# A mixture-of-experts tower: gate and sort moved ahead of the shared units, and at most two indirect DMAs in flight

**Profile.** The page is one execution under the profiler, slowest core; times in us unless marked ns, Lnnn a source line. Parts: engine busy times, 40 slices in busy tenths (PEclk is TensorE's granted clock), DMA queues, the critical chain, the costliest instruction groups (busy, mean ns, idle before and its releaser), DMA issues.

```text
span 507.9 us, 7360 instructions
## 1 busy us (share of the span) xinstructions
PE 390.9 (77%) x2561; PEld 320.0 (63%) x2561; DVE 183.1 (36%) x564; ACT 208.5 (41%) x423; POOL 194.7 (38%) x254
## 2 busy tenths in 40 slices
PE   0779998999499663999699996888797798787600
PEld 0548666666377553877498696777686687686500
DVE  0661858486840343425861121111121111121146
ACT  2641849473353143667232342332242342242243
POOL 6050263634210025400001546656656656656600
PEclk9995999999759795999978997989898798998955
DMA  8950349400215102110210233334344333444176
GB/s 216 254 173 3 85 117 297 156 1 3 93 59 174 56 1 54 43 34 0 96 47 5 48 140 136 140 119 152 137 133 137 131 135 138 137 128 137 68 206 179
DMA packets 35240, 55.43 MB, mean 109 GB/s; under 512 B 5431, under 2 KB 20397, under 8 KB 35209
## 3 DMA queue, kind: packets, MB, share of 16 engines
q1 hardware_dynamic: 30185, 46.25, 28.5%
q0 software_dynamic: 4480, 8.46, 6.7%
q10 hardware_dynamic: 544, 0.33, 0.3%
HBM read 28.63 MB, written 7.46 MB: 71 GB/s over the span
## 4 chain that ended last, share of the span: by engine, by line
PE 36%; issue 28%; DVE 9%; POOL 6%; POOLq 6%; DMA 6%; another core or an unknown queue 4%; ACT 2%; DVEq 1%; SPq 1%; ACTq 0%
PE bank L1481 12%; PE bank L1459 11%; PE bank L1469 4%; DVE dT L822 3%; DMA Xc<-in_x 2%; DMA out<-osb 2%; PE bank L1440 2%; PE bank L1439 2%; PE bank L1441 2%; PE bank L1504 2%; POOLq L598 1%; POOL QT L566 1%; POOLq L548 1%; POOL rstd L544 1%
## 5 line engine op out<-in xcount | busy, mean ns | idle before, releaser
L1481 PE MATMUL bank<-wbb,gf 128*128 128x128 f32 x512 | 72.5, 302 | 27.6 <-issue 27.6
L765 ACT ACTIVATE gf<-bank,wba 128x256 f32<-128x256 f32 x128 | 55.5, 474 | 93.2 <-PE bank L1459 45.0
L610 POOL DMA_INDIRECT xg<-yd,take x64 | 62.5, 977 | 78.9 <-DVE give L1143 59.7
L1481 PEld LDWEIGHTS bank<-wbb,gf 128*128 128x128 f32 x512 | 68.7, 216 | 30.3 <-issue 30.3
L617 POOL DMA_INDIRECT rd<-og,give x64 | 63.4, 990 | 61.1 <-DVE og L1155 45.8
L1459 PE MATMUL bank<-x,wba 128*128 128x256 f32 x256 | 65.4, 401 | 6.2 <-DVE x L1149 3.4
L1459 PEld LDWEIGHTS bank<-x,wba 128*128 128x128 f32 x256 | 49.8, 204 | 14.9 <-DVE x L1149 4.2
L765 ACT ACTIVATE gf<-bank,vcol 128x392 f32<-128x392 f32 x64 | 34.1, 589 | 53.8 <-PE bank L1441 34.1
L1155 DVE TENSOR_TENSOR og<-bank,wbb 128x256 f32<-128x256 f32 x32 | 13.6, 424 | 95.1 <-remote 52.6
L1469 PE MATMUL bank<-gf,ws 128*128 128x392 f32 x128 | 45.1, 495 | 0.0
L1149 DVE COPY x<-bank 128x256 f32<-128x256 f32 x32 | 13.5, 423 | 68.7 <-remote 27.8
(11 more groups left out here) (242 smaller groups left out, 638.4 us busy)
## 6 DMA issues: line engine op xcount, KB each, us to landing
wbb<-stb SPq DMA_DIRECT2D x32, 320.0 KB
Xc<-in_x SPq DMA_DIRECT2D x12, 784.0 KB, 6.8
wba<-sta SPq DMA_DIRECT2D x32, 258.0 KB
rk<-rd SPq DMA_DIRECT2D x16, 196.0 KB
Tt<-kpad SPq DMA_DIRECT2D x8, 300.1 KB
raw<-in_L_ffn_rw SPq DMA_DIRECT2D x1, 2048.0 KB, 10.2
yd<-ym SPq DMA_DIRECT2D x8, 196.0 KB
out<-osb SPq DMA_DIRECT2D x8, 196.0 KB
```

The costliest lines, as they stand in the source:

```text
L610: G.indirect_dma_start(out=xg[i % AHEAD][:, t, :], out_offset=None, in_=yd[:, :], in_offset=bass.IndirectOffsetOnAxis(ap=take[:, at:at + 1 ...
L765: nc.scalar.activation(gf[q % 2][:, o, 0:width(q)], bank[o][:, 0:width(q)], ACT.Gelu, bias=bias1(n, o)).then_inc(act_done, 1)
L1481: last = MM(bank[7][:, D * t:D * (t + 1)], gf[q % 2][:, o, 128 * t:128 * (t + 1)], wbb[i % WB][:, o * D:(o + 1) * D], start=o == 0, stop=o ...
```

**Timings so far.**

- median of 3 runs (lowest to highest): 509.81 us (509.23 to 515.73)
- the profiled execution: its time, its span: 509.81 us, 507.9 us
- busy: TensorE matmul / VectorE / ScalarE / GpSimd: 390.9 / 183.1 / 208.5 / 194.7 us
- 128 indirect DMA issues on GpSimd (64 gathers, 64 scatters): 62.5 + 63.4 us
- mean granted TensorE clock: 0.88 of full speed

**Computes.**

```python
h = patch_embed(x)                 # 64 images x 49 patches = 3136 tokens, D = 128
h = h + s4_convolution(layernorm(h))
t = layernorm(h).reshape(-1, D)    # the stage of the change begins here
hs = gelu(einsum('td,nfd->ntf', t, sw1) + sb1)        # 2 shared experts, F = 512
shared = einsum('ntf,ndf->td', hs, sw2) + sb2.sum(0)
probs = softmax(t @ gate_w.T + gate_b)                # 8 routed experts
top_v, top_i = top_k(probs, 2)
cw = zeros_like(probs).at[arange(T)[:, None], top_i].add(top_v)
hr = gelu(einsum('td,efd->etf', t, rw1) + rb1)
oe = einsum('etf,efd->etd', hr, rw2) + rb2
out = h + shared + einsum('etd,te->td', oe, cw)
```

**Change tried.** The gates of all eight groups, the choice of experts and the sort come first. Six shared units instead of twelve stand ahead of the blocks, and a shared unit follows every third block. The softmax is moved behind the choice, which is made on the logits; the ranks inside an expert come from a running sum on VectorE and two accumulating matmuls. The two weight tables are one, so a block has one weight copy. Each indirect DMA has a semaphore of its own, and GpSimd waits for an earlier one to land before it issues the next. A token's two result rows stand side by side, so a group is read back by one DMA instead of two.

```diff
-LEAD = 12
-EVERY = 6
+LEAD = 6
+EVERY = 3
...
             def load_weights(i):
                 e = sp_.value_load(ownint[0:1, i:i + 1], min_val=0, max_val=E - 1)
                 if i >= WB:
-                    sp_.wait_ge(act_done, FO * (AT[NSH + i - WB] + 1))
-                sp_.dma_start(wba[i % WB][:, :], sta[:, bass.ds(e, 1), :].rearrange("p e f -> p (e f)")).then_inc(ld_wa[i % WB], 16)
-                if i >= WB:
                     sp_.wait_ge(og_ready, i - WB + 1)
-                sp_.dma_start(wbb[i % WB][:, :], stb[:, bass.ds(e, 1), :].rearrange("p e f -> p (e f)")).then_inc(ld_wb[i % WB], 16)
+                sp_.dma_start(wb[i % WB][:, :], tab[:, bass.ds(e, 1), :].rearrange("p e f -> p (e f)")).then_inc(ld_w[i % WB], 16)
...
# GpSimd
-            for i in range(AHEAD):
-                gather(i)
-            for i in range(NB):
-                if i + AHEAD < NB:
-                    gather(i + AHEAD)
-                scatter(i)
+            def gather_landed(i, t):
+                pool.wait_ge(gathered[i % AHEAD][t], 16 * (i // AHEAD + 1))
+
+            def scatter_landed(i, t):
+                pool.wait_ge(scattered[i % 2][t], 16 * (i // 2 + 1))
+            for i in range(AHEAD):
                 for t in range(TILES_OF):
+                    if i >= 1:
+                        gather_landed(i - 1, t)
+                    gather(i, t)
+            for i in range(NB):
+                for t in range(TILES_OF):
+                    if i + AHEAD < NB:
+                        if t == 0:
+                            pool.wait_ge(tin_done, i + 1)
+                        if i == 0:
+                            gather_landed(AHEAD - 1, t)
+                        else:
+                            scatter_landed(i - 1, t)
+                        gather(i + AHEAD, t)
                 pool.wait_ge(og_ready, i + 1)
                 for t in range(TILES_OF):
+                    if i + AHEAD < NB:
+                        gather_landed(i + AHEAD, t)
+                    elif i >= 1:
+                        scatter_landed(i - 1, t)
+                    scatter(i, t)
...
# VectorE
             norm(7)
             low_y(0)
+            choose()
+            low_y(1)
             for q in range(NU):
...
+                if q == 0:
                     sort_places()
                     one_hots(0)
                     one_hots(1)
-                if q == S_HOT + 2:
+                if q == S_TURN - 1:
                     one_hots(2)
                     one_hots(3)
+                if q == S_TURN:
                     slot_tokens()
+                if q == S_TURN + 1:
+                    shares()
...
# TensorE
-            transpose_y(0)
-            gate(0)
+            for c in range(NG):
+                transpose_y(c)
+                if c >= 1:
+                    gate(c - 1)
+            gate(NG - 1)
             pe.wait_ge(w_hi, 2 * NX)
             pe.wait_ge(w_lo, NS)
             up(0)
...
+                if q == 0:
+                    count_places()
```

More of the change, by code:

```diff
@@ L66 @@
 NSH = NG * NS
-RA = FO + F
-RB = FO * D + D
+RW = FO + F + FO * D + D
 NJ = NPAIR * 2
@@ L83 @@
 NU = len(ORDER)
[L84 to L87, removed]
+S_EXP = 2
+S_TURN = 3
 V_BPATCH, V_GAMMA, V_BETA, V_RB2 = 0, 1, 2, 3
@@ L163, in tower @@
         ws1 = place("ws1", [D, NS, 2, F], "w", F32R)
-        sta = place("sta", [128, E, RA], "w")
+        tab = place("tab", [128, E, RW], "w")
         ws2 = place("ws2", [128, NS, FO * D], "w")
-        stb = place("stb", [128, E, RB], "w")
-        wba = [place(f"wba{i}", [128, RA], "w") for i in range(WB)]
-        wbb = [place(f"wbb{i}", [128, RB], "w") for i in range(WB)]
+        wb = [place(f"wb{i}", [128, RW], "w") for i in range(WB)]
         rbb = place("rbb", [128, E, D], "w")
+        colf = place("colf", [PAIR, 128], "w")
+        pidf = place("pidf", [128, 1], "w")
+        step256 = place("step256", [PAIR, NCNT], "w")
+        nothing = place("nothing", [PAIR, E], "w")
+        idf = place("idf", [PAIR, NPAIR], "w")
+        dump = place("dump", [128, NQ], "w")
+        allone = place("allone", [PAIR, PAIR], "w", BF16)
+        keep = place("keep", [PAIR, E, NPAIR + 1], "w")
+        rowof = place("rowof", [PAIR, 128, JG], "w", F16)
         assert end["w"] <= base + SA, (end["w"] - base, SA)
@@ L174, in tower @@
         yh = place("yh", [D, T], "y", F32R)
+        region("yf", end["y"], 0)
         yl = place("yl", [D, T], "y", F32R)
+        yf = place("yf", [D, T], "yf")
         rk_end = end["y"]
-        y32 = [place(f"y32{i}", [D, GT], "y") for i in range(2)]
         acc = place("acc", [D, GT], "y")
-        lg, pr, eq, rank = (place(n, [PAIR, NPAIR, E], "y") for n in ("lg", "pr", "eq", "rank"))
-        hot = [place(f"hot{i}", [PAIR, NPAIR, E], "y") for i in range(2)]
+        lg, pr, eq, tie = (place(n, [PAIR, NPAIR, E], "y") for n in ("lg", "pr", "eq", "tie"))
+        hots = place("hots", [PAIR, 2, NPAIR, E], "y")
+        tops = place("tops", [PAIR, 2, NPAIR], "y")
         red = place("red", [PAIR, NPAIR], "y")
-        cwk = [place(f"cwk{i}", [PAIR, NPAIR], "y") for i in range(2)]
+        cwk = place("cwk", [PAIR, 2, NPAIR], "y")
         sel = place("sel", [PAIR, E, NPAIR], "y", BF16)
+        cum = place("cum", [PAIR, E, NPAIR + 1], "y", BF16)
+        run = place("run", [PAIR, E, NPAIR + 1], "y")
+        ranks = place("ranks", [PAIR, E, NPAIR], "y")
         low = place("low", [PAIR, PAIR], "y", BF16)
-        allone = place("allone", [PAIR, PAIR], "y", BF16)
-        upto = place("upto", [PAIR, E * NPAIR], "y")
         cnt = place("cnt", [PAIR, E], "y")
@@ L219, in tower @@
         og = [place(f"og{i}", [128, TILES_OF, D], "x") for i in range(2)]
-        rowof = place("rowof", [PAIR, 128, JG], "x", F16)
+        ymx = [place(f"ymx{i}", [PAIR, GP, D], "x") for i in range(4)]
         assert end["x"] <= end["u"] + SH, (end["x"], end["u"])
@@ L245, in tower @@
         Av = [place(f"Av{i}", [PAIR, NQ, JG], "g", F16) for i in range(2)]
-        ym = [place(f"ym{i}", [PAIR, GP, D], "g") for i in range(4)]
-        first = place("first", [PAIR, E, NPAIR], "g")
+        ym = [place(f"ymg{i}", [PAIR, GP, D], "g") for i in range(4)]
+        ym = [(ym if c % 2 == 0 else ymx)[c // 2] for c in range(NG)]
         more = place("more", [PAIR, E, NCNT], "g")
@@ L253, in tower @@
         u = place("u", [PAIR, NPAIR, D], "u")
-        rk = [place(f"rk{i}", [PAIR, 2, GP, D], "rk") for i in range(RKS)]
+        rk = [place(f"rk{i}", [PAIR, GP, 2, D], "rk") for i in range(RKS)]
         scl = [place(f"scl{i}", [PAIR, GP, D], "rk") for i in range(2)]
@@ L300, in tower @@
         ld_toep = [sem(f"ld_toep{i}") for i in range(HB)]
[L301 to L304, removed]
+        ld_w = [sem(f"ld_w{i}") for i in range(WB)]
+        gathered = [[sem(f"gathered{i}_{t}") for t in range(TILES_OF)] for i in range(AHEAD)]
+        scattered = [[sem(f"scattered{i}_{t}") for t in range(TILES_OF)] for i in range(2)]
         ld_r = [sem(f"ld_r{i}") for i in range(RKS)]
         st_zero, st_k, st_out = sem("st_zero"), sem("st_k"), [sem(f"st_out{i}") for i in range(2)]
-        st_y = [sem(f"st_y{i}") for i in range(4)]
+        st_y = sem("st_y")
         lsrep_ready, par_T, ls_T, vec_T = sem("lsrep_ready"), sem("par_T"), sem("ls_T"), sem("vec_T")
@@ L374, in rows, with y32 @@
             return v.unsqueeze(0)
+        def y32(c):
+            return yf[:, tokens(c)]
         def over_l(v, k):
@@ L485, in load_routed @@
                     for i in range(2):
-                        sp_.wait_ge(scattered[i], 16 * TILES_OF * (NB // 2))
+                        for t in range(TILES_OF):
+                            sp_.wait_ge(scattered[i][t], 16 * (NB // 2))
                 if c >= RKS:
                     sp_.wait_ge(out_ready, c - RKS + 1)
-                for k in range(2):
-                    part = rd[T * k + GT * c:T * k + GT * (c + 1), :].rearrange("(p i) d -> i p d", p=GP)
-                    sp_.dma_start(rk[c % RKS][:, k, :, :], part).then_inc(ld_r[c % RKS], 16)
+                part = rd[0:2 * T, :].rearrange("(i p k) d -> i p k d", p=NPAIR, k=2)[:, GP * c:GP * (c + 1), :, :]
+                sp_.dma_start(rk[c % RKS][:, :, :, :], part).then_inc(ld_r[c % RKS], 16)
             def store(c):
@@ L576, in _ @@
                     inv_std(0, 2 * GP).then_inc(rstd_ready[0], 1)
[L578 to L589, removed]
@@ L591, in _ @@
-            G = nc.gpsimd
[L592 to L595, removed]
+            G = nc.gpsimd
+            pool.wait_ge(conv_done, 1)
+            G.iota(colf[:, :], [[1, 128]], base=0, channel_multiplier=0, allow_small_or_imprecise_dtypes=True)
+            G.iota(pidf[:, :], [[0, 1]], base=0, channel_multiplier=1, allow_small_or_imprecise_dtypes=True)
@@ new lines, in _ @@
+            G.iota(step256[:, :], [[BLK, NCNT]], base=0, channel_multiplier=0, allow_small_or_imprecise_dtypes=True)
```

(202 more changed lines are left out.)

87 lines of the change are left out of this document (23 added, 64 removed).

**After the run.** The kernel now needs 2.5% less time.

Measured together, twelve runs each, the kernel went from 511.93 to 500.78 us in the median; the ratio is 0.9747, 95% interval 0.9705 to 0.979. The forecast was 479 us, range 458 to 500: the direction was right, but the kernel gained 11 us, about a third of the 31 forecast, and its median lies 0.8 us above the range. The profiled execution after took 493.75 us (span 491.9) and is the fastest of its twelve, so its parts add up to less than the median. The executions of one kernel differ by some 10 us (493.75 to 507.08 after the change), so a pace per block that is read from one profiled execution is uncertain by about 0.3 us.

What follows compares the result with a forecast made beforehand. Gate and sort, then the routed blocks (GpSimd's issue about 163 us, TensorE about 168) were taken as bounds: indices at 250, 205 for the stretch and 25 of tail sum to 480 us; predicted 479, range 458 to 500.

Steps and rivals of the forecast that it cites:

- the 205 us for the stretch from the first gather to the last landing: Routed stretch of 32 blocks: 205 us in all forecast, with some unexplained stalls gone and waits for landings replacing them.
- Indices near 250 us, 26 us earlier: Gate and sort: gates done near 206 us, 27 us earlier, then the same 43 us of sort, indices near 250.
- Some unexplained stalls go: Routed stretch: some of VectorE's 52.6 us in ten stalls, up to 7.5 us each with releaser unnamed, would go.
- Landing is later behind the weight copies: Routed stretch: indirect DMAs behind weight copies land later than the last scatter's 2.24 us; no size given.
- TensorE needs 168 us for blocks and ten shared units: TensorE in the routed stretch: 32 blocks of 3.7 us and ten shared units of about 4.8, level with GpSimd's 163.
- The way to the other side: 8 us a block, 531 us: Routed stretch: indirect DMA pairs land in 4 us, 256 us for 32 blocks; slower by over 2% had chance 0.05.

**Why the prediction was right about the direction and wrong about the size.**

The main cause of the measured gain is that the blocks start earlier: six shared units moved from ahead of the blocks to between them, which the earlier sort makes possible. The first scatter went out at 263.1 us instead of 297.2, 34 us earlier; with the early sort and without the move it went out at 294.6. Of the 34 us 18 were given back, because the 31 blocks from the first scatter to the last took 202.6 us instead of 184.4; the tail stayed at 24.0 us. The profiled executions differ by these 16 us (507.9 to 491.9 us of span), the medians by 11 us.

The step of the prediction that failed is the 205 us for the stretch from the first gather to the last landing: it was 222. It took the landing of one scatter, 2.24 us, for that of every indirect DMA. Gathers take longer, 3.4 us at the median on the chain.

- *Indices near 250 us, 26 us earlier.* Right: the gates ended at 207.7 us (206 forecast) and the first gather went out at 245.7. But the earlier sort is worth nothing alone. With the early sort, no limit, and twelve shared units still ahead of the blocks, the first gather came at 248.7 us, the first block still ran at 283, and the ratio to the kernel before was 1.0008 (0.9947 to 1.007). With six units ahead and no limit it was 0.9711 (0.9596 to 0.9826). The move without the earlier sort was not tried.
- *205 us from first gather to last landing.* The forecast held that two indirect DMAs in flight nearly cover GpSimd's issue rate of 5.1 us a block, because the last scatter landed in 2.24 us. That is a fair figure for a scatter: 64 of them, issued every 1.27 us, landed in 2.2 us at the median. It isn't one for a gather: on the chain of the changed kernel the 18 gathers that were waited for had a median of 3.4 us, and two gathers with no scatter and no weight copy beside them took 3.1 and 3.6 us. Each of the two places in flight carries one gather and one scatter of every block, and mostly 0.3 or 0.7 us pass between a landing and the next issue. An estimate from these numbers is 3.4 + 0.3 + 2.2 + 0.7 = 6.6 us a block; 6.5 us was measured. With 2.24 us for both kinds the same sum gives 5.5.
- *Some unexplained stalls go.* They did go, and it brought nothing. Without the limit in the changed order the stalls return (50.0 us on ScalarE), the blocks take 195.5 us from first to last scatter, and the ratio is 0.9711 against 0.9747 with it: no difference that these intervals show. The stretch was 214 us without the limit, so the forecast's 205 would have been missed without it too.
- *Landing is later behind the weight copies.* Wrong as the cause: with 29 of the 32 copies left out the blocks still took 199.2 us between first and last scatter.
- *TensorE needs 168 us for blocks and ten shared units.* Right as a floor: with all indirect DMAs moved out of the stretch it took 164.7 us from first to last transpose, where the changed kernel took 202.5. Up to 10 us of this difference is TensorE's own busy time, at a granted clock of 0.97 instead of 1.00; the rest goes with the indirect DMAs. This is time that the change did not win.
- *The way to the other side: 8 us a block, 531 us.* The changed kernel didn't go that way. Times near 531 us came where the limit met the old order, by another sum: 6.6 us a block, and no earlier start. The limit alone in the kernel before made it 3.7% slower (527.82 us, ratio 1.0288 to 1.0446); the changed kernel with twelve shared units ahead took 526.53 us (ratio 1.0192 to 1.0381). Under the limit the pace is 6.5 to 6.6 us with four or with ten shared units between the blocks, so the six that moved in cost nothing there that these traces show, while ahead of the blocks they put off the first scatter by 35 us. The limit costs about 3 to 4% in the old order and nothing measurable in the new one.

The Trainium skill, on the page "DMA: Bandwidth & Descriptors", section "Anatomy of one DMA — SWDGE (gpsimd) path", puts the fixed cost of one GpSimd DMA at about 2 us, most of it the wait for the write's receipt. The scatters are near it, with 2.2 us at the median of 64; the gathers, with 3.4 us at the median on the chain, are not, and go by the measurement.

Three things stay open. Why a gather takes longer to land than a scatter was not settled; the ones on the chain are those that somebody waited for, so they may be slow ones among many. In the unlimited kernels the unnamed stalls are waits for TensorE as far as the one looked at shows (a copy on VectorE started 2.5 us after the recorded end of the transposes that it reads); what holds TensorE there is not known, only that such stalls are absent with two in flight and when no indirect DMAs run beside the blocks. And a limit of three or four in flight was not tried.

**What to carry to other kernels.**

When an engine paces a stretch through a fixed number of places in flight, work of other engines may fit inside the stretch at no cost, as six shared units did here, while the same work ahead of it puts off its start; move it in, and an earlier start is then worth something. Size a limit on transfers in flight by the landing of every kind of transfer that takes a place, with the gap after a wait added, not by one transfer of one kind. A wait that replaces an unnamed stall makes the profile readable, and may leave the time where it was.

**What the runs showed of the hardware.**

The same blocks and shared units take longer beside indirect DMAs, limited or not: from first to last transpose it took 164.7 us without them, 194.7 us with them unlimited (254.8 to 449.5) and 202.5 us with two in flight, for the same matmuls. Unlimited, the loss shows in part as stalls of up to 7.2 us on ScalarE and VectorE with no releaser in the records; limited to two, as landings of up to 4.0 us on the chain of the changed kernel. An indirect scatter landed 2.2 us after the start of its issue at the median of 64 issued back to back; a gather took 3.4 us at the median of the 18 on the chain of the changed kernel.
